# Expert slots in five PSUM banks: single gate and transpose banks, gathered rows beside the down product, and a new order of the matmuls

### What does this kernel compute?

```python
def per_expert(acc, params):
    Wg, Wi, Wo, we = params
    hid = jax.nn.silu(h @ Wg) * (h @ Wi)
    return (acc + hid @ Wo * we[:, None], None)
...
x = x + 0.5 * _L0_ffn_ref(_layernorm(x, axis=-1), L0_ffn_W_gate, L0_ffn_We_gate, L0_ffn_We_in, L0_ffn_We_out)
x = x + _L0_attn_ref(_layernorm(x, axis=-1), L0_attn_Wqkv, L0_attn_bqkv, L0_attn_Wo, L0_attn_bo)
x = x + 0.5 * _L0_ffn_ref(_layernorm(x, axis=-1), L0_ffn_W_gate, L0_ffn_We_gate, L0_ffn_We_in, L0_ffn_We_out)
```

### What was edited?

Gate and the transposed activation get one bank each in place of two, and up keeps two. The gathered rows (128 columns) and the down product (256 columns) share one bank. TensorE's order in a turn becomes gate of slot c, rows of slot c+1, up of slot c, activation of slot c-1, down product of slot c-2. The transpose of the rows now waits until VectorE has taken the down product of slot c-3 out of the shared bank (`q.y`), and the down product waits until VectorE has taken the rows of slot c+1 out (`q.xgl`).

```diff
--- before.py
+++ after.py
@@ -202,11 +202,11 @@
         MISC = ps("MISC", [P, 512])
         SB = [S0, S1]
         ST = [ST0, ST1]
-        gate_p = [S0[:, :], S1[:, :]]
-        up_p = [ST0[:, 0:512], ST0[:, 512:1024]]
-        hT_p = [ST1[:, 0:512], ST1[:, 512:1024]]
+        gate_p = ST0[:, 0:512]
+        up_p = [ST1[:, 0:512], ST1[:, 512:1024]]
+        hT_p = ST0[:, 512:1024]
         xg_p = PVB[:, 0:P]
-        y_p = MISC[:, 0:2 * D]
+        y_p = PVB[:, P:P + 2 * D]
         logit_p = MISC[:, 256:512].rearrange("p (k h e) -> p k h e", k=TILES, h=2)
 
 
@@ -700,11 +700,11 @@
                 if ok(c):
                     act.wait_ge(q.gate, j + 1)
                     wait(act, q.h, j - 1)
-                    act.activation(s_act[:, c % 2, :], gate_p[c % 2], ACT.Silu).then_inc(q.silu, 1)
+                    act.activation(s_act[:, c % 2, :], gate_p, ACT.Silu).then_inc(q.silu, 1)
                 if ok(c - 1):
                     act.wait_ge(q.hT, j)
                     wait(act, q.outp, j - 2)
-                    act.activation(hT_h[:, (c - 1) % 2, :], hT_p[(c - 1) % 2], ACT.Copy).then_inc(q.hTh, 1)
+                    act.activation(hT_h[:, (c - 1) % 2, :], hT_p, ACT.Copy).then_inc(q.hTh, 1)
                 if ok(c - 2):
                     act.wait_ge(q.outp, j - 1)
                     wait(act, q.y, j - 2)
@@ -997,7 +997,7 @@
                     dve.tensor_tensor(h_act[:, c % 2, :], up_p[c % 2], s_act[:, c % 2, :], ALU.mult).then_inc(q.h, 1)
                 if ok(c - 1):
                     dve.wait_ge(q.hTh, j)
-                    dve.tensor_tensor(hT_l[:, (c - 1) % 2, :], hT_p[(c - 1) % 2], hT_h[:, (c - 1) % 2, :].bitcast(f32),
+                    dve.tensor_tensor(hT_l[:, (c - 1) % 2, :], hT_p, hT_h[:, (c - 1) % 2, :].bitcast(f32),
                                       ALU.subtract).then_inc(q.hTl, 1)
                 if ok(c - 2):
                     dve.wait_ge(q.yB, j - 1)
@@ -1175,28 +1175,37 @@
                         skip_runtime_bounds_check_because="slot_w is min(., E - 1) * WE")
                     w_col.update(zip(range(lo, hi), vals_))
                 w_up, w_down = w_col.get(c), w_col.get(c - 2)
+                def project(dst, w, done):
+
+                    xh, xl = xg_h[:, c % 2, :], xg_l[:, c % 2, :]
+                    pe.matmul(dst, xh, flat[:, ds(w, F)], start=True, stop=False)
+                    pe.matmul(dst, xh, flat[:, ds(w + F, F)], start=False, stop=False)
+                    pe.matmul(dst, xl, flat[:, ds(w, F)], start=False, stop=True).then_inc(done, 1)
+
                 if ok(c):
                     wait(pe, q.xgl, j + 1)
+                    wait(pe, q.silu, j)
+                    project(gate_p, w_up, q.gate)
                 if ok(c + 1):
                     pe.wait_ge(q.xg[(c + 1) % RING], slot_ring_no(it, c + 1) * 16 + 16 + q.xg_base)
+                    wait(pe, q.y, j - 2)
                     pe.transpose(xg_p, xg[:, (c + 1) % RING, :], ident[:, :]).then_inc(q.xgT, 1)
                 if ok(c):
-                    xh, xl = xg_h[:, c % 2, :], xg_l[:, c % 2, :]
-                    for dst, free, done, base in ((gate_p[c % 2], q.silu, q.gate, 0), (up_p[c % 2], q.h, q.up, 1024)):
-                        wait(pe, free, j - 1)
-                        pe.matmul(dst, xh, flat[:, ds(w_up + base, F)], start=True, stop=False)
-                        pe.matmul(dst, xh, flat[:, ds(w_up + (base + F), F)], start=False, stop=False)
-                        pe.matmul(dst, xl, flat[:, ds(w_up + base, F)], start=False, stop=True).then_inc(done, 1)
+                    wait(pe, q.h, j - 1)
+                    project(up_p[c % 2], w_up + 1024, q.up)
                 if ok(c - 1):
                     pe.wait_ge(q.h, j)
-                    wait(pe, q.hTl, j - 2)
+                    wait(pe, q.hTl, j - 1)
                     r = (c - 1) % 2
                     for k in range(4):
-                        ins = pe.transpose(hT_p[r][:, P * k:P * (k + 1)], h_act[:, r, P * k:P * (k + 1)], ident[:, :])
+                        ins = pe.transpose(hT_p[:, P * k:P * (k + 1)], h_act[:, r, P * k:P * (k + 1)], ident[:, :])
                     ins.then_inc(q.hT, 1)
                 if ok(c - 2):
                     pe.wait_ge(q.hTl, j - 1)
-                    wait(pe, q.y, j - 2)
+                    if ok(c + 1):
+                        pe.wait_ge(q.xgl, j + 2)
+                    else:
+                        pe.wait_ge(q.y, j - 2)
                     r = c % 2
                     for k in range(4):
                         for part, src in enumerate((hT_h, hT_l)):
```

### What does the profiler show before the change?

One profiled execution on the slowest core, in us unless ns is written; L12 is line 12 of the kernel. 1 busy time (PEld: TensorE's weight loads), 2 busy tenths in 40 slices (PEclk: granted clock), 3 DMA queues, 4 the chain that ended last, 5 costly groups with the idle time before them and its releaser, 6 DMA issues.

```text
span 671.8 us, 13001 instructions
## 1 busy us (share of the span) xinstructions
PE 541.0 (81%) x3552; PEld 376.0 (56%) x3553; DVE 451.1 (67%) x979; ACT 359.2 (53%) x675; POOL 305.6 (45%) x658
## 2 busy tenths in 40 slices
PE   0601699999996999999999999998731599999960
PEld 0501588888874554455444554442431488888860
DVE  4699366666632888888888888881338466566645
ACT  1340355555521147888888888879400255555530
POOL 4374588888842111222222232111320478888840
PEclk9999999999999999999999999999855599999995
DMA  8660011111114343544455454510131111111106
GB/s 271 199 207 1 24 44 48 47 43 43 47 42 88 75 90 93 136 101 105 112 113 115 99 111 93 135 35 24 49 90 35 24 37 48 43 43 47 43 32 187
DMA packets 110376, 54.08 MB, mean 81 GB/s; under 512 B 72896, under 2 KB 96832, under 8 KB 110336
## 3 DMA queue, kind: packets, MB, share of 16 engines
q1 hardware_dynamic: 105216, 43.10, 25.2%
q0 software_dynamic: 5120, 10.50, 5.3%
HBM read 30.89 MB, written 22.68 MB: 80 GB/s over the span
## 4 chain that ended last, share of the span: by engine, by line
PE 59%; DVE 20%; issue 7%; POOL 5%; DMA 5%; ACT 3%; SPq 1%; POOLq 0%; DVEq 0%; ACTq 0%
PE MISC L1203 10%; PE S L1230 9%; PE PVB L1258 8%; DVE mx L1057 5%; PE ST L1243 4%; PE ST L1195 4%; PE S L1187 3%; PE S L1189 2%; PE ST L1189 2%; PE ST L1187 2%; PE S L1188 2%; PE ST L1188 2%; POOL big L544 2%; PE ST L1211 2%; DVE x_sb L859 1%
## 5 line engine op out<-in xcount | busy, mean ns | idle before, releaser
L1057 DVE TENSOR_REDUCE mx<-S 128x1 f32<-128x512 f32 x256 | 170.2, 682 | 36.1 <-PE S L1230 34.4
L731 ACT ACTIVATE big<-ST 128x1024 f32<-128x1024 f32 x128 | 130.3, 1021 | 26.2 <-PE ST L1243 24.5
L1230 PE MATMUL S<-stack,qz 128*128 128x512 f32 x256 | 116.3, 454 | 7.5 <-DMA qz<-qk_hop 2.9
L1203 PE MATMUL MISC<-w_exp,stack 128*128 x640 | 95.8, 292 | 2.7 <-DVE big L1006 2.7
L997 DVE TENSOR_TENSOR big<-ST,big 128x512 f32<-128x512 f32 x80 | 55.3, 691 | 60.6 <-ACT big L703 47.2
L1230 PEld LDWEIGHTS S<-stack,qz 128*128 128x128 f32 x256 | 48.9, 191 | 75.6 <-DVE mx L1057 45.2
L544 POOL DMA_INDIRECT big<-x_tok,row_now x80 | 80.1, 1002 | 13.4 <-issue 13.4
L554 POOL DMA_INDIRECT y_tok<-big,row_now x80 | 79.7, 997 | 12.5 <-issue 9.5
L1203 PEld LDWEIGHTS MISC<-w_exp,stack 128*128 128x128 f32 x640 | 81.2, 190 | 3.5 <-issue 3.5
L1243 PE MATMUL ST<-stack,kz 128*128 128x512 f32 x256 | 81.8, 402 | 0.6 <-ACT big L731 0.3
L1000 DVE TENSOR_TENSOR stack<-ST,stack 128x512 fp32r<-128x512 f32 x80 | 55.3, 691 | 25.1 <-ACT stack L707 25.1
(11 more groups left out here) (166 smaller groups left out, 913.2 us busy)
## 6 DMA issues: line engine op xcount, KB each, us to landing
stack<-qk_hop SPq DMA_DIRECT2D x16, 512.0 KB, 3.9
qk_hop<-qk_hl SPq DMA_DIRECT2D x96, 64.0 KB, 2.0
big<-in_w_gate_up SPq DMA_DIRECT2D x8, 512.0 KB, 5.0
x_tok<-xn_v SPq DMA_DIRECT2D x4, 1024.0 KB, 6.8
att_hop<-o_sb SPq DMA_DIRECT2D x16, 256.0 KB, 4.1
qz<-qk_hop SPq DMA_DIRECT2D x64, 48.0 KB
big<-in_w_down SPq DMA_DIRECT2D x8, 256.0 KB, 5.4
yg<-y_tok SPq DMA_DIRECT2D x16, 128.0 KB, 2.2
```

The source lines that it names most:

```text
L731: act.activation(prob[:, cp, b, :, :].rearrange("p c s -> p (c s)"), ST[k % 2][:, :], ACT.Exp, scale=HD ** -0.5).then_inc(a_exp, 1)
L1057: dve.tensor_reduce(mx[:, c % 2, u:u + 1], SB[u % 2][:, :], X, ALU.max).then_inc(a_max, 1)
L1203: ins = pe.matmul(y_p, src[:, r, P * k:P * (k + 1)], flat[:, ds(w_down + (2048 + 256 * k), 2 * D)], start=(k == 0 and part == 0), stop=(k ...
L1230: pe.matmul(SB[u % 2][:, :], qz[:, b, P * ch:P * (ch + 1)], k_st(r), start=True, stop=True).then_inc(a_s, 1)
```

### What were the times without the change?

| | |
|---|---|
| time, median of 3 runs (lowest to highest) | 673.51 us (672.97 to 673.54) |
| the profiled execution: its time, its span | 673.53 us, 671.8 us |
| slot turns in one execution (2 stages of 40 slots) | 80 |
| TensorE busy over the span | 541.0 us (81%) |
| TensorE busy from 84.60 to 113.50 us (ten turns) | 28.90 of 28.90 us |
| VectorE, ScalarE busy there | 18.41 us, 16.46 us |
| mean granted TensorE clock there | 1.00 |

### Did it help?

The edit cost 4.9% of the run time.

The changed kernel takes 706.45 us (median of 4 runs, 705.88 to 707.47) against 673.52 us before in the same job. The ratio is 1.0492, with a 95% interval from 1.0473 to 1.0510: slower by 33 us. The profiled execution has a span of 704.9 us, 33.1 us above the 671.8 us of before.

A forecast was written before the change was run, and what follows sets the result against it. TensorE was taken to bound the expert stages at 2.89 us a turn. A stall of 0.26 to 0.38 us over 80 turns, 21 to 30 us, on top of 673.5 us led to 700 us, range 690 to 708.

The forecast's parts named there:

- TensorE sets the pace of the slots: Expert stages: TensorE is busy for 28.90 of 28.90 us in ten turns, has no work to lose; only new waits move time.
- The main cause: Rows' transpose: its new wait for the down product of the turn before is the one that counts, with only gate between.
- The forecast loop: Each turn: down product, evacuation, transpose, up, activation and down product form a closed loop, so nothing takes up the stall.
- The size of the stall: Rows' transpose starts 1.0 to 1.1 us into the turn, not 0.72: 0.26 to 0.38 us lost, 21 to 30 over 80 turns.
- The end of the sum: VectorE ends summing the down product 0.92 us into the turn, or 0.80 us where VectorE is free sooner.
- Its release: After VectorE's end, the weight load of the rows' transpose that it releases starts some 0.09 us later.
- The 0.1 us we put between weight load and matmul: Rows' transpose: an estimated 0.1 us more from weight load to its matmul, which a running TensorE hides.
- The down product's wait for the new rows is just met: Rows' copy and subtraction end about 1.0 us after the transpose; up and the activation's transposes take as long.
- The single gate and activation banks come free well ahead of use: Gate and transposed activation, one bank each: both were claimed to be free well before TensorE needs them; no size given.
- The strongest way to no loss: Down product's sum ends within gate's 0.7 us, ScalarE and VectorE having idle time; time stays 673.5 us; within 0.2% given 0.05.

### Why was the prediction right in its cause and short in its size?

Most of the 33 us are lost because TensorE must wait in every turn until VectorE has summed the down product out of the shared bank: 27.8 us lie in the 68 turns behind the first ones of each stage, called later turns here. The other 5.3 us lie in the fill, the first five turns of each stage, where mainly the single gate bank holds TensorE up.

- **TensorE sets the pace of the slots, and the change takes no work from it.** Right. Before, ten turns kept TensorE busy for 28.90 of 28.90 us; after, the same number of matmuls is made, and nothing runs in the freed banks that could win time back.
- **The main cause: the rows' transpose waits in every turn until the down product of the turn before has been taken out of PSUM.** Right, and shown. With this wait alone, and the down product in a bank of its own, the kernel took 707.93 us, as long as the changed one (706.45 us). With the bank of its own and neither new wait it took 680.0 us, and the later turns were back at 2.92 us, where the change has 3.34 us and the kernel before 2.93 us. The forecast loop, from the down product through its evacuation to the transpose and back, holds too: with VectorE's low part of the activation moved behind the sum, the turns stayed at 3.34 us, and the sum still began right behind ScalarE's copy of the down product. The wait belongs to the sharing: the Trainium skill, "PSUM — Partial Sum Buffer", section "PSUM bank collisions raise a hardware error", says that two engines must not be at one bank in the same quadrant of partitions at the same time, even at different columns. No run here shows a collision; the traces show what keeping the engines apart costs.
- **The size of the stall, 0.26 to 0.38 us in a turn, 21 to 30 us in all.** This term was too small: the later turns lost 0.41 us on average, 27.8 us over 68 of them. (By its own figures, 1.0 less 0.72, its lower end should have been 0.28 us.) The end of the sum, forecast at 0.80 to 0.92 us into the turn, was right: it was 0.81 us in one turn after the change and 0.90 us in another. Its release took 0.11 us where 0.09 was forecast; the row behind the 0.09 holds three reductions of 0.69 us that overlap, and read so it gives about 0.06. The 0.1 us put between weight load and matmul was 0.03 us (93.92 to 93.95). What was left out is the restart: behind the wait, the first down matmul starts 1.27 us after the rows' transpose (93.95 to 95.22), against 1.15 us where the transpose waits for nothing (102.56 to 103.71 with the bank of its own). The weight load of the next matmul then begins 0.11 us after the transpose and not under it. Over 68 turns these 0.12 us make some 8 us, by estimate.
- **The down product's wait for the new rows is just met.** Right for ordinary turns: with this wait alone they took 2.90 us. It missed the turns in which TensorE also loads weight addresses, where the wait costs 0.3 to 0.6 us each and 6.7 us in all when it acts alone; why it does so stays open. On top of the main wait little of that is left: the later turns took 224.6 us in all with the main wait alone and 226.9 us with both.
- **The single gate and activation banks come free well ahead of use.** This is the step that failed, in the fill of the pipeline. The second slot's gate needs the first slot's Silu, and ScalarE loads a table of 1.28 us ahead of that; TensorE stood idle for 1.23 us, where two banks had hidden it. The Trainium skill, "ScalarE activation tables: per-element evaluation and per-set limits", section "What a function is on this engine", gives 1283 ns for such a load; the trace agrees with its 1.28 us. With the bank of its own for the down product, the second gate bank made the difference between 680.0 and 674.85 us, the time of before. On the changed kernel it gave back 2.6 us (706.45 to 703.9 us).
- **The strongest way to no loss, that the sum ends within the gate's 0.7 us.** It didn't come about: the sum's end hangs on ScalarE's copy of the down product. With VectorE's low part of the activation moved behind the sum, the sum still ended 0.89 and 0.79 us into two neighbouring turns, and the turns stayed at 3.34 us.
- **The sum, 700 us with a range of 690 to 708.** The 706.45 us lie inside, but the terms of the sum gave 703.5 us at most (673.5 and 30 us), so it is the margin above them that the time fell into. The part above 700 us is the restart in the later turns, and the fill.

### What carries over to other kernels?

Before two tiles share a PSUM bank, lay out the round trip: from the writer's last matmul through every evacuation to the next write in that bank. Where TensorE sets the pace and the work that it has in between is shorter, expect to pay the difference, and a restart behind it (0.12 us here), in every turn; here 0.7 us of gate stood against 0.8 to 0.9 us until the end of the evacuation and 0.11 us until TensorE's next weight load. A buffer that is free in time in the steady turns must be looked at in the first turns as well, where a table load or another first-time cost stands in the chain.

### What did the runs show that I had not expected?

- With the down product in a bank of its own, its wait for the new rows, a wait late in TensorE's list that was met in ordinary turns, cost 0.3 to 0.6 us in each turn with register loads or the loop's jump (3.21 against 2.90 us, 3.69 against 3.07 us), with no engine named as releaser.
- VectorE's sum starts 0.03 us after ScalarE's copy in one turn and 0.12 to 0.15 us after it in the next, in the changed kernel and with the low part moved behind the sum alike, and also where VectorE had been idle before both. What sets the difference stays open.
- In the first turns of a stage, 512-column matmuls start 0.43 us apart (74.06 to 74.48 in the changed kernel), later 0.23 us. In the first stage the windows view gives a granted clock of 1.00 even there, but the trace's first record of the clock begins only at 76.4 us. In the second stage the view gives 0.50, the lower of the two levels, for the slow pace, and 1.00 behind it. The first line is the changed kernel, the second the kernel before:

```profile
544.20:554.30 10.10, 8.10 (x21) 5.75 (x22) 2.25 (x5) 3.69 (x7) 5.15 (x12) 0.50 0.12 34
528.00:534.40 6.40, 5.26 (x14) 3.96 (x15) 1.47 (x4) 2.96 (x6) 5.07 (x12) 0.50 0.19 44
```

The changed kernel stays at the low clock for 10.1 us after its first transpose in that stage, the kernel before for 6.4 us; the idle time ahead of the second gate (1.18 us) falls into these 10.1 us. What the clock adds to the loss in the fill, no run separates from the wait.
